# A two-layer kernel (context experts, then routed experts): another order of POOL's second-norm scales and of the shared up products

**Trace summary.** How to read it: one execution, slowest core, us unless ns; L and a number is a source line. 1 busy time by engine, 2 the same in 40 slices (tenths; PEclk the granted TensorE clock), 3 DMA queues, 4 the chain that set the end, 5 groups by cost and what they waited for, 6 DMA issues and landing times.

```text
span 169.7 us, 3302 instructions
## 1 busy us (share of the span) xinstructions
PE 129.0 (76%) x903; PEld 114.5 (67%) x903; DVE 99.8 (59%) x352; ACT 74.8 (44%) x202; POOL 106.7 (63%) x114
## 2 busy tenths in 40 slices
PE   4993798992499976999539999999999999940000
PEld 1441577991398866899438999999999999820000
DVE  1796587594356486188858575387387278429400
ACT  4584545570636341433313475575575556510000
POOL 1078879999988498001727777577777244467740
PEclk9999579999789996599995799999999999995555
DMA  5973266999981010100312332233333110093620
GB/s 164 374 260 99 63 178 195 394 412 338 386 253 62 0 66 4 62 0 0 94 65 62 122 100 95 69 97 116 83 107 90 40 65 28 8 334 106 206 93 0
DMA packets 9969, 22.43 MB, mean 132 GB/s; under 512 B 2046, under 2 KB 5374, under 8 KB 9952
## 3 DMA queue, kind: packets, MB, share of 16 engines
q0 software_dynamic: 3984, 11.58, 21.7%
q1 hardware_dynamic: 5264, 10.10, 17.4%
q10 hardware_dynamic: 704, 0.55, 1.0%
HBM read 18.02 MB, written 5.11 MB: 136 GB/s over the span
## 4 chain that ended last, share of the span: by engine, by line
PE 54%; POOL 19%; DVE 8%; DMA 6%; issue 5%; ACT 3%; POOLq 1%; ACTq 0%; DVEq 0%
POOL we_lo L379 8%; PE up L1263 5%; PE up L1267 5%; PE up L1264 5%; PE down_bank L1291 4%; PE down_bank L1292 3%; PE down_bank L1295 3%; PE up L1162 3%; PE up L1164 3%; PE up L1168 3%; PE logits L1249 2%; POOL xt L349 2%; DMA w_raw<-result_rows 2%; POOL ws_lo L379 2%; DMA result_rows<-hm,result_row 2%
## 5 line engine op out<-in xcount | busy, mean ns | idle before, releaser
L398 POOL DMA_INDIRECT hn<-rows,source_row x23 | 22.9, 995 | 21.9 <-DVE source_row L847 15.5
L404 POOL DMA_INDIRECT result_rows<-hm,result_row x18 | 18.3, 1017 | 13.2 <-ACT hm L603 9.5
L379 POOL TENSOR_TENSOR we_lo<-w_raw,we_hi 128x1216 fp32r<-128x1216 f32 x8 | 22.2, 2790 | 0.1
L976 DVE TENSOR_TENSOR w_raw<-up,sg_a 128x176 f32<-128x176 f32 x23 | 7.8, 340 | 16.8 <-ACT sg_a L591 16.5
L1263 PE MATMUL up<-we_hi,ht_hi 128*128 x46 | 15.9, 347 | 0.0
L1037 PE MATMUL acc<-ones_b 128*128 128x512 bf16 x45 | 15.0, 483 | 1.1 <-POOL power L345 1.1
L1264 PE MATMUL up<-we_lo,ht_hi 128*128 x46 | 15.5, 338 | 0.0
L1291 PE MATMUL down_bank<-we_hi,hidt_hi 128*128 x46 | 13.5, 315 | 1.0 <-ACT hm L603 1.0
L1162 PE MATMUL up<-h_hi,ws_hi 128*128 128x256 f32 x48 | 13.9, 310 | 0.4 <-DVE hb L898 0.4
L349 POOL DMA_INDIRECT xt<-x,nat x8 | 8.1, 1008 | 9.1 <-DVE nat L663 7.5
L1164 PE MATMUL up<-h_hi,ws_lo 128*128 128x256 f32 x48 | 12.8, 289 | 0.0
(11 more groups left out here) (201 smaller groups left out, 426.2 us busy)
## 6 DMA issues: line engine op xcount, KB each, us to landing
w_raw<-w_expert SPq DMA_DIRECT2D x8, 608.0 KB, 5.1
we_hi<-w_expert POOLq DMA_DIRECT2D x7, 608.0 KB, 6.5
w_raw<-result_rows SPq DMA_DIRECT2D x4, 384.0 KB, 4.5
w_raw<-w_shared SPq DMA_DIRECT2D x3, 384.0 KB, 6.0
hn<-ctx_t SPq DMA_DIRECT2D x4, 256.0 KB, 4.6
rows<-hn SPq DMA_DIRECT2D x4, 256.0 KB, 2.1
hn<-rows,source_row POOLq DMA_INDIRECT x23, 2.8
result_rows<-hm,result_row POOLq DMA_INDIRECT x18, 2.7
```

Source lines behind the costliest of these rows:

```text
L379: pool.tensor_tensor(block_lo(b), w_raw[:, b % RAW, 0:cols], f32(block_hi(b)), ALU.subtract).then_inc(w_los, 1)
L398: pool.indirect_dma_start(slot_in[:, i % SLOT_INS, :], None, rows2, bass.IndirectOffsetOnAxis(source_row[:, i:i + 1].bitcast(U32), 0)).the ...
L404: pool.indirect_dma_start(result_rows, bass.IndirectOffsetOnAxis(result_row[:, i:i + 1].bitcast(U32), 0), slot_out[i % SLOT_OUTS], None, b ...
```

**Old kernel.**

| | us |
|---|---|
| median of 3 runs | 171.69 |
| lowest and highest run | 169.78, 172.53 |
| the profiled execution, its own time | 171.51 |
| its span in the profile | 169.7 |

**Computes.**

```python
x = x + _L0_xattn_ref(_layernorm(x), token_ids, ctx, ctx, ctx)    # 4 experts of 256 x 256, chosen by token id
x = x + _L0_ffn_ref(_layernorm(x), gate_w, w1, w2, w3, sw1, sw2, sw3)

def _L0_xattn_ref(h, token_ids, Wg, Wu, Wd):
    ...
    for e in range(4):
        y = (silu(h @ Wg[e].T) * (h @ Wu[e].T)) @ Wd[e]
        out = where(expert_ids == e, y, out)
def _L0_ffn_ref(xt, ...):
    scores = softmax(xt @ gate_w.T); top_w, top_idx = top_k(scores, 2)
    for e in range(8):                                            # hidden width 176
        y += dense_w[:, e] * ((silu(xt @ w1[e].T) * (xt @ w3[e].T)) @ w2[e].T)
    z = (silu(xt @ sw1.T) * (xt @ sw3.T)) @ sw2.T                 # shared expert, hidden width 352
    return y + z
```

**Change tried.** On POOL, `norm_2(0)` runs ahead of the low part of block 5 and not behind it, `norm_2(1)` and `norm_2(2)` move forward by one and two low parts or more, and the low parts of blocks 8 to 10 move behind `norm_2(3)` and the three hidden low parts. On ACT, each pair of `apply_2` and each `h2_high` of the pair loop comes one round later, and the last `h2_high` of the loop behind it. On TensorE, the router's products and the woven shared up products come one round later, `down_a` ahead of them, and all nine remaining shared up products stand ahead of the slots; the numbering of the late slots stands ahead of `slot_turn(1)`. The pair loop has fillers (matmuls without use) in 3 rounds and not in 5.

```diff
--- before.py
+++ after.py
@@ -40,24 +40,22 @@
 BEHIND = 4
 LAST = GROUPS - 1
 WARM_UPS = (4, 4, 22)
-FILLERS = 5
+FILLERS = 3
 
 FIRST = -(-(EARLY * TOP * P - EB * (P - 1)) // P)
 ONE_BANK = FIRST + 2
 
 READ_BACK = ((0, EARLY // 2), (EARLY // 2, EARLY), (EARLY, NT))
-WEAVE = 9
+WEAVE = 10
 CAST = SHARED_TILES + 1
 
-AT_ONCE, BEFORE_SLOTS = 3, 10
-UPS_AMONG_SLOTS = {2: 10, 4: 11}
+AT_ONCE = 3
 HIDDENS_AMONG_SLOTS = {1: 3, 2: 4, 3: 5, 6: 6, 7: 7, 8: 8, 11: 9, 12: 10, 13: 11}
 DOWNS_AMONG_SLOTS = {5: 1, 10: 2, 15: 3}
 UP_USES = [use for i in range(PAIRS + 2) for use in (("pair", i), ("shared", i - WEAVE))
            if use[1] in range(PAIRS if use[0] == "pair" else AT_ONCE)]
-UP_USES += [("shared", n) for n in range(AT_ONCE, BEFORE_SLOTS)]
-UP_USES += [use for i in range(TILES) for use in (("slot", i), ("shared", UPS_AMONG_SLOTS.get(i)))
-            if use[1] is not None]
+UP_USES += [("shared", n) for n in range(AT_ONCE, STEPS)]
+UP_USES += [("slot", i) for i in range(TILES)]
 
 CONSTS = dict(before=P, iota_r=P, thr=EA + 1, p8=1, tval=NT, tile_m=NT, e_no=EA - 1, pair_no=PAIRS, p_no=1, p_neg=1,
               slot_no=TILES, lower=(EB + 1) * EB, back_no=TOP * NT, e_all=EB)
@@ -423,23 +421,24 @@
             scales(0, 6, 8, 8)
             weights_lo(1)
             weights_cast(CAST + 1)
-            for b in range(2, 6):
+            for b in range(2, 5):
                 weights_lo(b)
                 weights_cast(CAST + b)
             norm_2(0)
-            weights_cast(BLOCKS - 1)
+            weights_lo(5)
+            weights_cast(CAST + 5)
+            norm_2(1)
             weights_lo(6)
+            weights_cast(CAST + 6)
+            norm_2(2)
             weights_lo(7)
-            norm_2(1)
-            weights_lo(8)
             hidden_lo(0)
-            norm_2(2)
-            weights_lo(9)
-            weights_lo(10)
+            hidden_lo(1)
+            norm_2(3)
+            hidden_lo(2)
+            for b in range(8, BLOCKS):
+                weights_lo(b)
             pool.memset(hid_s[:, :, IB:FB * P], 0.0).then_inc(hid_zero, 1)
-            hidden_lo(1)
-            hidden_lo(2)
-            norm_2(3)
             for i in range(FIRST):
                 gather_slots(i)
             for i in range(FIRST, SLOT_INS):
@@ -559,23 +558,24 @@
                 if 1 <= i < PAIRS + 1:
                     hidta_high(i - 1)
                 for m in range(LAST):
-                    if i == 2 * m + 7:
+                    if i == 2 * m + 8:
                         apply_2(2 * m)
                         apply_2(2 * m + 1)
-                    if i == 2 * m + 8:
+                    if i == 2 * m + 9 and m < LAST - 1:
                         h2_high(m)
                 if 0 <= i - WEAVE - 1 < AT_ONCE:
                     hidden_hi(i - WEAVE - 1)
                 if 0 <= i - WEAVE < AT_ONCE:
                     silu(i - WEAVE)
+            h2_high(LAST - 1)
+            hidden_hi(AT_ONCE - 1)
             apply_2(NT - 2)
             apply_2(NT - 1)
+            h2_high(LAST)
             shared_copy(0)
-            h2_high(LAST)
             silu(3)
-            silu(4)
             exponents(0, EARLY, 0)
-            for n in range(5, BEFORE_SLOTS):
+            for n in range(4, STEPS):
                 silu(n)
 
             def slot_copy(i):
@@ -611,8 +611,6 @@
                     hid_copy(i - 1)
                 if i + 2 < TILES:
                     slot_copy(i + 2)
-                if i in UPS_AMONG_SLOTS:
-                    silu(UPS_AMONG_SLOTS[i])
                 if i in DOWNS_AMONG_SLOTS:
                     shared_copy(DOWNS_AMONG_SLOTS[i])
                 if i >= 2:
@@ -941,8 +939,8 @@
                     norm_shift(7)
                 if 1 <= i < PAIRS + 1:
                     hidta_low(i - 1)
-                for m in range(LAST):
-                    if i == 2 * m + 8:
+                for m in range(LAST - 1):
+                    if i == 2 * m + 9:
                         h2_low(m)
                 if i >= 2:
                     add_result(i - 2)
@@ -952,6 +950,7 @@
                     hidden(i - WEAVE)
 
 
+            h2_low(LAST - 1)
             choose(0, EARLY)
             h2_low(LAST)
             early_places()
@@ -1202,27 +1201,29 @@
                     turn_hid(i - 1)
                 if i < FILLERS:
                     warm_up(3)
+                if i >= 2:
+                    down_a(i - 2)
                 for m in range(LAST):
                     if i == 2 * m + 8:
                         turn_2(m)
-                    if i == 2 * m + 9:
+                    if i == 2 * m + 10:
                         gate(m)
                 if 0 <= i - WEAVE < AT_ONCE:
                     up(i - WEAVE)
-                if i >= 2:
-                    down_a(i - 2)
-            gate(2)
+            gate(LAST - 1)
+            turn_2(LAST)
             down(0)
-            turn_2(LAST)
+            gate(LAST)
             up(3)
             count(0, EARLY, 0)
-            gate(LAST)
             for n in range(4, 8):
                 up(n)
             number(0, EARLY, 0)
-            up(8)
+            for n in range(8, 10):
+                up(n)
             count(EARLY, NT, 1)
-            up(9)
+            for n in range(10, STEPS):
+                up(n)
 
 
             pe.wait_ge(experts_ready, 1)
@@ -1298,20 +1299,17 @@
             for i in range(2):
                 hold_expert(i)
             slot_turn(0)
+            number(EARLY, NT, 1)
             slot_turn(1)
             for i in range(TILES + 2):
                 if i < TILES:
                     slot_products(i)
-                if i == 0:
-                    number(EARLY, NT, 1)
                 if i + 2 < TILES:
                     hold_expert(i + 2)
                 if 1 <= i < TILES + 1:
                     hid_turn(i - 1)
                 if i + 2 < TILES:
                     slot_turn(i + 2)
-                if i in UPS_AMONG_SLOTS:
-                    up(UPS_AMONG_SLOTS[i])
                 if i in DOWNS_AMONG_SLOTS:
                     down(DOWNS_AMONG_SLOTS[i])
                 if i >= 2:
```

**Forecast.** Between 38 and 87 us turns of three engines, not one, were taken to hold the kernel. Sum: 171.7 - 7.5 (shared products earlier) - 2.7 (slots) - 0.5 (fillers) + 1 (clock) = 162.0 us, range 158.5 to 167.5.

**Outcome.** Run time went down by 3.8%.

The changed kernel took 163.91 us (median of 10 runs, 162.8 to 165.18), the kernel before 170.74 us beside it (median of 10, 169.78 to 173.22). The medians differ by 6.8 us. The ratio of the fast runs alone is 0.9615, 95% interval 0.9571 to 0.966, which is 6.6 us. The profiled execution of the changed kernel has a span of 161.4 us, before it was 169.7 us, so the two traces differ by 8.3 us.

The account below looks back on a forecast made before the run.

Parts of the forecast that it names:

- The stall at pair 8: TensorE idles 4.9 us for hm because norm_2(0) starts late on POOL; starting it earlier should remove about 4.5 us.
- The last scales about 10 us earlier: On POOL, the last norm's scales would wait for the last moment, not low parts 8 to 10: about 10 us earlier.
- What is given back: silu(3) waits for all low parts, idling TensorE 3 to 5 us before up(5); shared products there resume 7 to 8 us earlier.
- The slots: Two shared products of 1.36 us each move into TensorE's 4.1 us wait for ht_lo; the full slots lose 2.7 us.
- The clock behind the new hole: A granted clock that falls in TensorE's new gap before up(5) takes back about 1 us.
- The fillers: Fewer filler matmuls in the pair loop give nought to 1 us.

**Why the prediction was right in its time, and where its sum was wrong.**

**The measured outcome.** The changed kernel took 163.9 us against a forecast of 162.0 (range 158.5 to 167.5). The gain over the kernel before is 6.8 us, where 9.7 us were forecast from a start of 171.7 us; the kernel before took 170.7 us beside the changed one, which brings the two times 1.0 us nearer by luck. The main cause of the gain is the new order on POOL: with POOL's order of before put back alone, the changed kernel took 168.3 us, 4.4 us more, and TensorE waited 10.1 us for the rows of the second norm where the changed kernel waits 1.0 us, above all ahead of the first turn (4.3 us) and the last (3.9 us). The second part is the two shared products that moved ahead of the slots: put back among the slots, the kernel took 167.2 us, 3.3 us more. One part of the change costs time: with the router's last product, `gate(LAST)`, put back behind the first shared product and the early count, the kernel took 162.2 us, 1.7 us less. The three add up to 6.0 us of the 6.8. By the ratios to the kernel before, taken beside each run, they are 3.5, 2.3 and 2.0 us, so each is known to about 1 us. The later round on ACT and the fewer fillers were not run by themselves.

**The stall at pair 8** (forecast: about 4.5 of 4.9 us go). Right, and a little smaller: the row of 4.9 us is gone, but TensorE waits 1.0 us for the same norm ahead of its turn, so 3.9 us went. `norm_2(0)` starts at 37.19 us, 1.0 us behind its moment's start and no longer 3.1.

**The last scales about 10 us earlier.** Right in kind, too small: 66.01 to 53.13 us, 12.9 us. The forecast put their lateness down to the two expert low parts ahead of them. But the last moment itself started only at 62.77 us before, and at 51.75 in the changed kernel: 11.0 of the 12.9 us are a pair loop that ends earlier (1.4 us of them one shared product that now runs behind it), and 1.9 us are the shorter queue on POOL.

**What is given back.** This is the step that failed. The forecast had TensorE idle for 3 to 5 us before the shared product `up(5)`, because `silu(3)` waits for all low parts, and the shared products there 7 to 8 us earlier. In the changed kernel `silu(3)` runs at 69.16 us, 5.5 us after the last low part, and held nobody; `up(5)` starts 3.4 us earlier than before (71.14 against 74.49 us). The low parts cost time in another way: while POOL runs one, the two operations with which DVE marks the chosen experts, `hit` and `chosen`, stand still: the second `hit` took 2.81 us and `chosen` 2.67, where 0.20 and 0.21 us do when POOL is quiet. `h2_low(LAST)`, the low part of the last normalized rows, stands behind them on DVE, and `gate(LAST)` waits for it on TensorE, which is idle for 4.2 us. The first shared product behind it came only 3.1 us earlier than before, and the first slot product 2.8 us. The proof is in two runs: with POOL made to wait for `chosen`, `hit` and `chosen` took 0.33 (both) and 0.21 us and the kernel 161.9 us; with `h2_low(LAST)` moved ahead of the choice, and the choice still held by POOL, the kernel took 158.2 us. The wait that the forecast named exists, and in its size: in the first of these runs the low parts end 3.4 us later, `silu(3)` waits 7.5 us for them, and TensorE 4.1 us ahead of `up(5)`. It was the second obstacle in line, not the first.

The Trainium skill, in "SBUF — State Buffer", sections "Who interferes with whom" and "Summary: rules for kernel authors", says that a DVE instruction with two SBUF inputs contends with a GpSimd instruction that reads SBUF, and that the one that comes second is blocked until the first has ended. By that rule the trace agrees: `hit` and `chosen` have both inputs in SBUF, and each of the long ones ends with a low part of POOL (61.0 and 63.7 us against 60.9 and 63.65 us); the reduction of the logits from PSUM at 56.13 us, in the middle of a low part, took 0.26 us, as it did with POOL idle in the run in which POOL waits.

**The slots** (forecast: 2.7 us less). The stretch from the first slot product to the last is 5.5 us shorter. With the two products put back it was 3.3 us longer again (61.8 us against 58.5), 2.7 of them the products' own time; the other 2.2 us against the kernel before (63.9 us) come from the rest of the change. In the first 10 us of the slots the granted clock rose from 0.66 to 1.00, where the waits of 2.9 and 1.1 us at the start of the slots had gone before it; with the products put back it was 0.50 for 3 us and 0.81 for 5 us. That the clock makes up the 2.2 us is likely but not shown by a run. The forecast counted the products' own time and no gain of the clock.

**The clock behind the new hole** (forecast: about 1 us). From 65.0 to 69.7 us the granted clock is 0.50; the two halves of `up(3)` are 1.28 us apart, where 0.68 us is usual, and the router's products took 1.9 us where 1.1 us did for the pair before. That is about 2 us (1.2 and 0.8) against the full clock. Against the kernel before it is about 1 us, as forecast, though for a hole at another place: there the clock was 0.50 from 65.0 to 71.5 us, and `up(3)` took 2.5 us where it now takes 2.7. Over the whole execution the mean granted clock rose, from 0.882 to 0.907.

**The fillers** (forecast: nought to 1 us). No run takes them apart. The second moment starts 1.7 us earlier (36.18 against 37.84 us), but the pair loop was reordered too.

So the total came out near because errors cancelled. In the two traces, which differ by 8.3 us, 2.8 us are won ahead of the slots and 5.5 within them; the forecast had 7.5 and 2.7.

**What to carry to other kernels.**

When an operation of POOL moves in time, list what DVE does in its new place, and look for operations with both inputs in SBUF: each can wait for a whole operation of POOL, 2.7 us here for one of 0.2 us. Put what others wait for ahead of such operations in the queue: moving one operation of 0.7 us ahead of the choice on DVE was worth 5.8 us. A lead of one engine is worth what the next queue lets through: of 10.9 us on POOL 4.4 us reached the end, and with that one operation moved as well, 10.2 us (168.3 against 158.2 us).

**What the hardware showed that was not expected.**

Not only two-input operations of DVE stand still beside POOL's low parts. With the low parts moved behind `chosen`, `full` (a shift of 128x8 int32 with one input and a constant) took 1.78 us and `room` 2.83 us, where each takes 0.17 us in the changed kernel; the same page of the Trainium skill ("Who interferes with whom") lists `tensor_scalar` among the operations that can take both port pairs when their operands meet the conditions, and the trace agrees: they end with POOL's second and third low part (64.4 and 67.3 us against 64.4 and 67.1). `n_early`, an operation of the same kind and size just ahead of them (62.44 us), reads PSUM and took 0.17 us beside a low part. MAX8 (0.51 us for six) and FIND_INDEX8 (0.16 us) ran at their usual times beside POOL.

Nor does every operation of POOL hold them. With POOL's order of before put back, `hit` and `chosen` ran at 64.52 and 64.89 us in 0.33 (both) and 0.21 us, while POOL ran `rstd`, a two-input operation of only 128x2 elements, for 0.70 us from 64.37 us. Why this one lets them through is not shown.

The granted clock was low behind idle time of TensorE, but by how much differs between executions. Behind the hole of 4.2 us in the changed kernel it was 0.50 for 4.7 us; with `gate(LAST)` put back behind the early count the hole was 3.7 us, and the clock 0.63 for 4 us and 0.76 for 8 us behind it. That run had the early count 5 us earlier and still won only 1.7 us. The two kernels have the same TensorE instructions up to the end of `down(0)`, and the same wait of 1.7 us ahead of them (until 55.0 and 55.1 us); yet `down(0)` ran at a clock of 0.55 and took 3.9 us in the one trace, and at 1.00 and took 2.2 us in the other. What a hole costs by the clock can't be read from one trace.
